# Causal mask as a bias that VectorE adds in the maxima, zero rows in the score products, and other copies at the stage borders

## What was changed

In the ring of the causal attention TensorE no longer writes the mask. VectorE adds a bias row block (zeros, with a triangle in its last 128 columns) and takes the maximum in one instruction per head, which also writes the sum back. In the second product the 128 columns on the diagonal of all four heads form a piece of their own in one bank; the mask is written there first, by two products for the whole bank, and the four score products add to it. The stacks of q and k get 14 zero rows, so that the score products have 62 and 64 rows in both attentions. The mask's temporary tiles live only until the end of the first projections. Each half of v is stored to DRAM by one transfer, whole rows of a partition, and loaded by two per group. The constant rows of the second pair of groups are sent after the loads of q and k, and TensorE waits for them only ahead of group 2.

```diff
-SROWS = HD * len(Q_HALVES)
-AROWS = SROWS + 2
+DROWS = HD * len(Q_HALVES)
+SROWS = HALF - 2
+AROWS = HALF
...
-MASKED = -1e30
+MASKED, LOWEST = -1e30, -3e38
...
-        constants(p)
-        project_rope(p)
+        with ExitStack() as early:
+            p.ident_bf = p.sb("ident_bf", [P, P], BF16, early)
+            p.causal = p.sb("causal", [P, P], BF16, early)
+            constants(p)
...
+            pool.wait_ge(shaped, 3)
+            set_rows(p, pool, p.qs[0], p.ks[0], p.ones_in)
             for j in range(2):
                 for half in range(2):
                     to, of = slice(j * HALF, (j + 1) * HALF), slice(half * HALF, (half + 1) * HALF)
                     pool.dma_start(p.pick[to, half, :], p.ident_bf[of, :]).then_inc(p.masks_in, 16)
-                    for form in range(2):
-                        pool.dma_start(p.masks[form][to, half, :], p.causal[of, form, :]).then_inc(p.masks_in, 16)
-
-
-def set_ones(p, eng, k, done):
-
+                    pool.dma_start(p.mask[to, half, :], p.causal[of, :]).then_inc(p.masks_in, 16)
+
+
+def set_rows(p, eng, q, k, done):
+
+
+    rest = SROWS - DROWS
+    zeros = p.ident[0:rest, HALF:P]
     for j in range(2):
-        rows = slice(j * HALF + SROWS, j * HALF + AROWS)
-        eng.dma_start(k[rows, :, :].bitcast(F32).rearrange("o h (r c) -> o (h r) c", c=P),
+        base = j * HALF
+        eng.dma_start(q[base + DROWS:base + SROWS, :, :, :].bitcast(F32).rearrange("o c h (r n) -> o (c h r) n", n=HALF),
+                      zeros.unsqueeze(1).broadcast_to([rest, 2 * GH * ST, HALF])).then_inc(done, 16)
+        eng.dma_start(k[base + DROWS:base + SROWS, :, :].bitcast(F32).rearrange("o h (r n) -> o (h r) n", n=HALF),
+                      zeros.unsqueeze(1).broadcast_to([rest, 2 * GH * ST, HALF])).then_inc(done, 16)
+        eng.dma_start(k[base + SROWS:base + AROWS, :, :].bitcast(F32).rearrange("o h (r n) -> o (h r) n", n=P),
                       p.ones[:].unsqueeze(1).broadcast_to([2, GH * ST, P])).then_inc(done, 16)
...
 def load_v(p, sp, layer, g):
-    s = g % VSETS
-    sp.dma_start(p.va[s][:].rearrange("p t h c -> p t (h c)"),
-                 p.v_scr[layer][g, :, :].rearrange("(t p) c -> p t c", p=P)).then_inc(p.v_in[layer][s], 16)
+    s, (b, hg) = g % VSETS, divmod(g, NG)
+    for h in range(HALVES):
+        sp.dma_start(p.va[s][:, h * CT:(h + 1) * CT, :, :].rearrange("p t h c -> p t (h c)"),
+                     p.v_scr[layer][b * HALVES + h].rearrange("p (t n) -> p t n", t=CT)[:, :, hg * GH * VW:(hg + 1) * GH * VW]).then_inc(p.v_in[layer][s], 16)
 
 
 def store_v(sp, scr, b, h, vout, stored):
-
-    for hg in range(NG):
-        sp.dma_start(scr[bass.ds(b * NG + hg, 1), h * CH:(h + 1) * CH, :].rearrange("o (t p) c -> p (o t) c", p=P),
-                     vout[:, :, hg * GH:(hg + 1) * GH, :].rearrange("p t h c -> p t (h c)")).then_inc(stored, 16)
+    sp.dma_start(scr[bass.ds(b * HALVES + h, 1), :, :].rearrange("o p n -> p (o n)"), vout[:].rearrange("p t h c -> p (t h c)")).then_inc(stored, 16)
...
+        tri = sb("tri", [P, S], BF16) if causal else None
...
+        def place_of(i, width):
+            n = heads_a_bank(width)
+            return i // n * CH + i % n * width
+
+
+
         def pieces_of(kt, c):
-            n = heads_a_bank(CH - first_q(kt, c))
-            return [(kt, h, n) for h in range(0, GH, n)]
+            lo = first_q(kt, c)
+            out = []
+            if causal and c * CH + lo == kt * P:
+                out.append((kt, 0, GH, lo, lo + P))
+                lo += P
+            if lo < CH:
+                n = heads_a_bank(CH - lo)
+                out += [(kt, h, n, lo, CH) for h in range(0, GH, n)]
+            return out
...
-                set_ones(p, sp, ks[1], ones_in)
                 for g in range(2, SLOTS):
                     load_qk(p, sp, layer, g, qs[g // 2], ks[g // 2])
+                set_rows(p, sp, qs[1], ks[1], ones_in)
...
+                if causal:
+                    nc.gpsimd.memset(tri[:], 0.0).then_inc(tri_made, 1)
+                    pool.wait_ge(tri_made, 1)
+                    nc.gpsimd.affine_select(out=tri[:, S - P:S], in_=tri[:, S - P:S], compare_op=ALU.is_ge, fill=MASKED, base=0,
+                                            pattern=[[-1, P]], channel_multiplier=1).then_inc(tri_made, 1)
                 behind.prepare(pool)
...
-                        _, h, heads = piece
+                        _, h, heads, lo, hi = piece
                         n = piece_number[g, c, piece]
                         act.wait_ge(s_full, n + 1)
-                        nc.scalar.activation(probs[j % 2][:, h:h + heads, lo:CH], s_ps[n % SB][:, 0:heads * (CH - lo)].rearrange("p (n w) -> p n w", n=heads),
+                        nc.scalar.activation(probs[j % 2][:, h:h + heads, lo:hi], s_ps[n % SB][:, 0:heads * (hi - lo)].rearrange("p (n w) -> p n w", n=heads),
                                              ACT.Exp, scale=SCALE).then_inc(exp_done, 1)
...
+                    if causal:
+                        for i in range(heads):
+                            at = place_of(i, width)
+                            scores = ps[:].rearrange("p b c -> p (b c)")[:, at:at + width]
+                            last = nc.vector.tensor_tensor_reduce(scores, scores, tri[:, S - width:S], 1.0, LOWEST, ALU.add, ALU.max, out[:, i:i + 1])
+                        last.then_inc(ring_free, 1)
...
-                def mask(ps, base, form, last):
-
-                    for half in range(2):
-                        cols = slice(half * HALF, P) if form == 0 else slice(0, (half + 1) * HALF)
-                        rows = slice(base, base + HALF)
-                        last = nc.tensor.matmul(ps[:, cols], p.pick[rows, half, :], p.masks[form][rows, half, cols], start=False, stop=half == 1)
-                    return last
+                def mask(ps, base):
+
+                    for half in (1, 0):
+                        cols, rows = slice(0, (half + 1) * HALF), slice(base, base + HALF)
+                        nc.tensor.matmul(ps[:, :, cols], p.pick[rows, half, :], p.mask[rows, half, cols].unsqueeze(1).broadcast_to([HALF, GH, (half + 1) * HALF]),
+                                         start=half == 1, stop=False)
 
 
                 def score(g, number, qt, h, heads):
                     q, k, base = pair_of(g)
                     rows, ps = slice(base, base + SROWS), ring[number % 2]
                     width = (qt + 1) * P if causal else S
-                    in_bank = heads_a_bank(width)
                     for i in range(heads):
                         for lo in range(0, width, CH):
                             hi = min(width, lo + CH)
                             yield hi - lo
                             if qt == h == i == lo == 0:
+                                if g == 2:
+                                    pe.wait_ge(ones_in, 16 * 6)
                                 pe.wait_ge(qk_in[g % SLOTS], 16 * LOADS * (g // SLOTS + 1))
                             if i == lo == 0 and number >= 2:
                                 pe.wait_ge(ring_free, number - 1)
-                            bank, at = (lo // CH, 0) if width > CH else (i // in_bank, i % in_bank * width)
-                            diagonal = causal and hi == width
-                            last = nc.tensor.matmul(ps[:, bank, at:at + hi - lo], q[rows, qt // CT, h + i, qt % CT * P:(qt % CT + 1) * P], k[rows, h + i, lo:hi],
-                                                    start=True, stop=not diagonal)
-                            if diagonal:
-                                last = mask(ps[:, bank, at + hi - lo - P:at + hi - lo], base, 0, last)
+                            at = lo if width > CH else place_of(i, width)
+                            last = nc.tensor.matmul(ps[:, at // CH, at % CH:at % CH + hi - lo], q[rows, qt // CT, h + i, qt % CT * P:(qt % CT + 1) * P], k[rows, h + i, lo:hi],
+                                                    start=True, stop=True)
                     last.then_inc(ring_full, 1)
 
                 def keys_by_queries(g, c, kt):
                     q, k, base = pair_of(g)
-                    rows, lo = slice(base, base + AROWS), first_q(kt, c)
-                    width = CH - lo
+                    rows = slice(base, base + AROWS)
                     for piece in pieces_of(kt, c):
-                        _, h, heads = piece
-                        n = piece_number[g, c, piece]
+                        _, h, heads, lo, hi = piece
+                        n, width = piece_number[g, c, piece], hi - lo
+                        diagonal = causal and c * CH + lo == kt * P
+                        if diagonal:
+                            yield 3 * CH // 2
+                            if n >= SB:
+                                pe.wait_ge(exp_done, n - SB + 1)
+                            mask(s_ps[n % SB][:].rearrange("p (n w) -> p n w", n=heads), base)
```

(56 more changed lines are left out.)

## What the kernel has to compute

```python
def attention_1(x):                       # no mask, biases, rotary position
    q, k, v = heads(x @ q_w.T + q_b), heads(x @ k_w.T + k_b), heads(x @ v_w.T + v_b)
    q, k = apply_rope(q), apply_rope(k)
    probs = softmax(einsum('bhqd,bhkd->bhqk', q, k) * 16 ** -0.5)
    return merge(einsum('bhqk,bhkd->bhqd', probs, v)) @ out_w.T + out_b

def ffn(z):
    x = rmsnorm(z, ln1_w)
    scores = einsum('bqhd,bkhd->bhqk', x @ Wq.T, x @ Wk.T) / 4    # heads of 16
    scores = where(causal, scores, finfo.min)
    attn = merge(softmax(scores) @ heads(x @ Wv.T)) @ Wo.T
    mod = 0.1 * tanh(attn @ A)
    h = rmsnorm(z, ln2_w)
    gate = silu(h @ W_in_base.T + mod * (h @ A) @ B)
    return z + gate * (h @ W_up_base.T) @ W_down.T

x = x + layernorm(attention_1(layernorm(x)))
x = x + layernorm(ffn(layernorm(x)))
```

## Where the time went without the edit

| What | Value |
|---|---|
| median of 3 runs | 2186.31 us (2184.73 to 2187.11) |
| profiled execution, its own time | 2186.6 us |
| span of the profile | 2184.8 us |
| mean granted TensorE clock | 0.913 of full speed |
| PE busy | 1889.8 us (86%) |
| DVE busy | 1366.5 us (63%) |
| ACT busy | 1083.7 us (50%) |
| POOL busy | 291.4 us (13%) |

### Its profile

How to read it: one execution, slowest core, us unless ns; L and a number is a source line. 1 busy time by engine, 2 the same in 40 slices (tenths; PEclk the granted TensorE clock), 3 DMA queues, 4 the chain that set the end, 5 groups by cost and what they waited for, 6 DMA issues and landing times. The chain is left out here.

```text
span 2184.8 us, 32454 instructions
## 1 busy us (share of the span) xinstructions
PE 1889.8 (86%) x12440; PEld 1075.2 (49%) x12440; DVE 1366.5 (63%) x1848; ACT 1083.7 (50%) x2034; POOL 291.4 (13%) x256
## 2 busy tenths in 40 slices
PE   4892888888888888896982999999999998999998
PEld 4771333333333333334551555555555553788887
DVE  4873888888888888833771566766666660333333
ACT  1120377777777777773331155555555553333432
POOL 4332000000000000001110460000000000343442
PEclk9995699999999999997996589997889895999999
DMA  5579033345333342001889545473453301111210
GB/s 187 182 189 176 14 47 45 45 63 81 50 47 45 45 61 40 16 9 47 256 242 226 86 76 71 63 106 48 57 76 53 52 17 46 35 43 38 77 39 20
DMA packets 204921, 170.28 MB, mean 78 GB/s; under 512 B 78520, under 2 KB 164360, under 8 KB 204792
## 3 DMA queue, kind: packets, MB, share of 16 engines
q1 hardware_dynamic: 200664, 160.61, 38.1%
q0 software_dynamic: 2192, 5.40, 1.0%
q10 hardware_dynamic: 1936, 2.50, 0.4%
HBM read 95.71 MB, written 71.30 MB: 76 GB/s over the span
## 5 line engine op out<-in xcount | busy, mean ns | idle before, releaser
L694 DVE TENSOR_REDUCE a_rmax<-a_ring 128x1 f32<-128x1024 f32 (+6 forms) x864 | 961.8, 1143 | 375.9 <-PE a_ring L741 233.6
L665 ACT ACTIVATE a_p<-a_s 128x512 f32<-128x512 f32 (+1 forms) x1632 | 848.6, 594 | 548.8 <-PE a_s L781 325.8
L808 PE MATMUL a_o_ps<-a_p,v 128*32 128x512 f32 (+3 forms) x3584 | 464.2, 592 | 0.0
L760 PE MATMUL a_ring<-k,q 48*128 48x512 f32 (+3 forms) x896 | 371.2, 489 | 103.5 <-DMA a_k<-ones 76.3
L781 PE MATMUL a_s<-a_q,a_k 50*128 50x512 f32 (+3 forms) x896 | 344.3, 454 | 26.5 <-ACT a_p L665 26.5
L781 PE MATMUL a_s<-q,k 50*128 50x512 f32 (+3 forms) x896 | 343.3, 453 | 25.3 <-ACT a_p L665 25.3
L760 PE MATMUL a_ring<-a_k,a_q 48*128 48x512 f32 (+3 forms) x896 | 334.4, 445 | 25.7 <-DVE a_rmax L694 24.8
L781 PEld LDWEIGHTS a_s<-a_q,a_k 50*128 50x128 f32 x896 | 162.5, 195 | 258.7 <-ACT a_p L665 176.8
L781 PEld LDWEIGHTS a_s<-q,k 50*128 50x128 f32 x896 | 162.0, 194 | 248.8 <-ACT a_p L665 172.9
L760 PEld LDWEIGHTS a_ring<-k,q 48*128 48x128 f32 x896 | 169.7, 214 | 137.7 <-issue 77.7
L760 PEld LDWEIGHTS a_ring<-a_k,a_q 48*128 48x128 f32 x896 | 151.7, 190 | 36.9 <-DVE a_rmax L694 34.8
(11 more groups left out here) (175 smaller groups left out, 2374.9 us busy)
## 6 DMA issues: line engine op xcount, KB each, us to landing
v<-v_scr SPq DMA_DIRECT2D x32, 512.0 KB, 13.5
q<-q_scr SPq DMA_DIRECT2D x96, 128.0 KB, 7.2
k<-k_scr SPq DMA_DIRECT2D x48, 256.0 KB, 9.1
a_q<-q_scr SPq DMA_DIRECT2D x96, 128.0 KB, 7.4
a_k<-k_scr SPq DMA_DIRECT2D x48, 256.0 KB, 9.4
v_scr<-r_v SPq DMA_DIRECT2D x32, 256.0 KB, 3.2
q_scr<-r_parts SPq DMA_DIRECT2D x16, 512.0 KB, 2.8
k_scr<-r_parts SPq DMA_DIRECT2D x16, 512.0 KB, 2.9
```

The lines of the kernel that those rows point to most:

```text
L665: nc.scalar.activation(probs[j % 2][:, h:h + heads, lo:CH], s_ps[n % SB][:, 0:heads * (CH - lo)].rearrange("p (n w) -> p n w", n=heads), A ...
L694: nc.vector.tensor_reduce(out, scores, AX.X, ALU.max).then_inc(ring_free, 1)
L760: last = nc.tensor.matmul(ps[:, bank, at:at + hi - lo], q[rows, qt // CT, h + i, qt % CT * P:(qt % CT + 1) * P], k[rows, h + i, lo:hi], st ...
L808: last = nc.tensor.matmul(o_ps[h * VW:(h + 1) * VW, lo:CH], va[g % VSETS][:, kt, h, :], probs[j % 2][:, h, lo:CH], start=kt == 0, stop=kt ...
```

## A guess before measuring

The prediction took TensorE to set the pace in the causal attention, with VectorE taking part of its saving. It summed 40 us from the ring's mask products and 35 us from the borders to 75 us less: 2110 us, range 2055 to 2155.

## On the chip

New time over old: 1.0063, so slower.

The changed kernel took 2200.34 us (median of 20 runs, 2180.77 to 2226.73) against 2185.52 us for the kernel before, measured with it: a ratio of 1.0063, with a 95% interval of 1.0037 to 1.0090. A few executions ran far longer than the rest at a lower clock, three of these 20 (2213.96 to 2226.73 us) and one of the experiments' (2886.84 us, clock 0.55); no ratio here counts them, nor does the time given for that experiment.

What follows compares the result with a forecast made beforehand.

Steps and rivals of the forecast that it cites:

- the split as even: Second product of the causal attention: fewer mask instructions against 384 more products from splitting off the diagonal, taken as even.
- 40 us of the ring's mask products: Causal ring: 1,024 mask products go, worth 46 to 133 us, of which the forecast kept 40 us.
- TensorE's busy time sets the pace of the causal attention: Causal attention: TensorE sets the pace, busy 455.8 of 480 us at clock 0.89, VectorE for 317 us.
- VectorE takes part of the saving: Causal attention: VectorE, filled for 435 to 463 us of 480, takes part of TensorE's saving, so 40 us is kept.
- VectorE's added 62 us: Causal ring: 512 reads by head instead of 352 raise VectorE's fixed part from 56 to 118 us, by 62 us.
- The way of ending slower that the prediction named: Causal attention: fused instruction at half the reduction's rate, VectorE needing some 300 us more, kernel about 2330 us; any slower end 0.10.
- Zero rows counted as nothing: Plain attention, closer to VectorE's limit (624 of 780 us): more rows in its products counted for nothing.
- 35 us from the borders: Two attention starts, where TensorE waits 37.9 and 38.4 us: no wait for rows of ones, fewer v packets, 18 us each.

## Review

### Why the prediction was wrong

The forecast was 75 us faster (2110 us); the kernel became 0.6% slower (2200.34 against 2185.52 us), 90 us off. The main cause is the split of the diagonal in the second product, with the mask written once per bank: with that part alone undone the kernel took 2155.92 us, 44 us less, and was 1.2% faster than before. Two steps of the prediction failed: it took the split as even, which cost 44 us, and it kept 40 us of the ring's mask products, of which nothing came. Together they are 84 of the 90 us. The forecast priced TensorE's work by its busy time, and took the clock of the kernel before (0.89 in mid-stage) as given. Low-clock time below is the time that TensorE had the lower of its two clock levels.

- **The split as even.** The prediction set fewer mask instructions against 384 more score products and took the sum as zero. In instructions the split is no loss (3,872 products in the stage against 4,256 with the mask by head); in time it is 44 us. Most of it goes by the clock that TensorE is granted: in the causal attention the low-clock time was 232 us with the split and 132 us without it, and 203 against 97 us when the ring's mask was back on TensorE. At the full clock the stage moves at the same pace either way: in 10 us ScalarE was busy for 6.0 us with the split and for 5.9 without. At the low clock it was busy for 4.3 us (mean of 14 such stretches in the kernel without zero rows). By an estimate from these, 100 us more of low clock lose about 28 of the 35 us by which the stage differs. What in the split brings the clock down, the short products or the mask's wait for a whole bank, was not separated. TensorE's idle time does not tell it either: at the full clock it was idle for 1.3 of 10 us in the changed kernel, and for 0.9 in the one with no mask in the ring, whose low-clock time was longer (289 us).
- **46 to 133 us of mask products gone from the ring, 40 us of it kept.** The premise was that TensorE's busy time sets the pace of the causal attention. In the same 480 us its busy time fell by 31 us, and the exponentials got no further (266.40 against 266.67 us of ScalarE's time). With both masks as before the change, and all else as changed, the kernel took 2154.39 us; with the ring's mask on VectorE it took 2155.92 us, a difference within the noise. The pace at the full clock was the same (5.9 of 10 us), and the low-clock time was 35 us longer without the mask products. The reason that the prediction gave for keeping only a part, that VectorE takes part of the saving, is not it either: with no mask in the ring at all, so that neither engine paid for it, the time was 2199.29 us, that of the changed kernel, at a clock of 0.78 instead of 0.82 in the stage. Why the products cost nothing at the full clock stays open. In the timeline before, a ring product and a product of the second kind run side by side (1503.40 and 1503.41 us, 0.5 us each), so taking some of the former away need not shorten the stretch; no run tests this.

```profile
1503.40 0.49 PE L760 MATMUL a_ring<-k,q 48*128 48x512 f32 x1
...
1503.41 0.50 PE L781 MATMUL a_s<-a_q,a_k 50*128 50x512 f32 x1
```

- **VectorE's added 62 us.** The term came from an estimated 0.23 us fixed for each fused instruction, which no run shows. From one of 512 columns to the next it was 0.61 us; the prediction's 1.04 ns a column makes 0.53 of it, which leaves 0.08 us. VectorE's busy time in the causal attention rose by 33 us (390.4 to 423.1 us), as the read of a result overlaps the next instruction. It was not what set the end. The way of ending slower that the prediction named, a fused instruction at half the reduction's rate, did not come about either.
- **Zero rows counted as nothing.** The prediction said so of the plain attention, whose clock was 0.98 with and without the rows, and left the causal attention out. There it was wrong. With products of 48 and 50 rows in place of 62 and 64 the kernel took 2258.30 against 2200.34 us, and with the second mask by head 2261.44 against 2155.92 us. The clock in the causal attention was 0.66 and 0.65 without the rows, 0.82 and 0.89 with them. The kernel before had no such rows and still 0.84, with the ring's mask products on TensorE. This suggests that the rows are needed most where those products are gone, but those two kernels differ in their copies too, and why the rows keep the clock up no run shows.
- **35 us from the borders.** Right in the mechanism, wrong in the sum: TensorE's wait at the two attention starts fell from 37.9 and 38.4 to 26.5 and 27.4 us, 22 us in all. The transfers of the zero rows took it back: the first product of v came 11.7 us later, and TensorE waited 19.9 us for the first maxima of the causal attention behind them in the queue. Without the zero rows the causal attention began 26.1 us earlier than before the change (1177.94 against 1204.06 us) and waited 7.3 us for its first maxima.

The parts add up roughly: zero rows and borders with the old masks give 33 us (2187.61 to 2154.39 us, measured together), VectorE's mask nothing, and the split takes 44 us, which makes 11 us slower where 15 us were measured. That 33 us come close to the 35 us forecast for the borders is luck: the causal attention began only 7.1 us earlier, and became 24.8 us shorter in spite of the wait for its maxima, with a low-clock time of 97 in place of 203.5 us. What the zero rows and the borders gave each with the old masks was not run apart.

### What to carry to other kernels

Where a stage's granted clock is below 1, price a change by what it does to the clock as well as by the instructions it saves. Work taken off TensorE can come back as a lower clock. So compare the work done in equal stretches at the same clock, and the time spent at each clock, separately. When one change has several parts, undo them one at a time: here two parts worth 33 us of gain and 44 us of loss stood in one diff, and the part that looked largest, half the mask products gone, gave no gain that could be measured. Constant rows that are sent once still take a place in a queue: here the first maxima waited 19.9 us behind them. Sending the rows behind whatever the next stage waits for first is worth trying; it was not run here.

### What the runs showed of the hardware

The granted clock differed with the rows of the score products, though the added rows hold only zeros. In the causal attention without them, second mask by head, TensorE was busy for 692.9 of 742.5 us at a mean clock of 0.65; with them it was busy for 539.2 of 617.1 us at 0.89. By busy share alone the two would stand the other way round: 93% at the lower mean clock, 87% at the higher, though products at a low clock last longer and so raise the share themselves. The plain attention's clock was 0.98 with and without them.

The Trainium skill, "TensorE: Matmul & The Clock Gate", section "What's actually happening", says that the low clock is the default and that activity releases it, with two levels, 1.2 and 2.4 GHz. The records here agree on the two levels (0.5 and 1.0 only).

Less work for TensorE or VectorE in the stage also came with a lower clock: with the split diagonal, the low-clock time of the stage was 203 us with the ring's mask on TensorE, 232 us with it on VectorE, and 289 us with none, and the stage took 660, 652 and 661 us.

VectorE's add-and-maximum over a PSUM operand and a bf16 operand, written back in place, ran at the reduction's rate: 1241 ns for 1,024 columns against 1225 ns for the plain reduction, and 142 ns for the read of the result, which overlaps the next.
